# Unrolled FP4 layers with work moved off VectorE, and linear attention with its two rounds overlapped, in a 12-stage transformer kernel

## The edit

Linear attention: the loop becomes one straight order in which the projections of round 1 come ahead of the sums of round 0. All four chunks get statistics, normed values and feature buffers of their own. ScalarE no longer computes the ReLU: VectorE forms the shifted projection and takes its maximum with 0 while it adds the logarithm. The denominator's addition moves into TensorE, as two accumulated matmuls, and a copy of a sum on ScalarE is gone. The output bias is added to x by VectorE ahead of time, in place of one matmul per tile. The outer sequence of VectorE is the last part of the first hunk below.

FP4 layers: the loop becomes one straight order with chunks rounded two ahead. Normalising is moved to ScalarE as two passes (subtract the mean, multiply by the inverse deviation). At the end of a chunk, ScalarE copies half the output out of PSUM, and GpSimd adds it to the residual. The work on the chunk past the end is gone. The arithmetic of the rounding is the same nine VectorE operations.

```diff
 class Linear:
     def tensor(self, pe):
...
-                    nc.tensor.matmul(out, K.a_out[:, i, t * P:(t + 1) * P], K.w.a_o, start=True, stop=False)
-                    m = nc.tensor.matmul(out, K.w.ones[0:1, :], K.w.a_bo, start=False, stop=True)
...
+        transpose(0)
+        project(0)
+        transpose(1)
+        project(1)
+        sums(0)
+        out(0)
+        sums(1)
+        out(1)
     def scalar(self, act):
...
+        normed_T(0)
+        act.wait_ge(S.scale_ready, 1)
+        magnitudes(0)
+        values(0)
+        exponentials(0)
+        normed_T(1)
+        logs(0)
+        magnitudes(1)
+        values(1)
+        exponentials(1)
+        logs(1)
     def vector(self, dve):
...
+        def shift(j, n):
+            dve.wait_ge(S.abs_done, 4 * j + n + 1)
+            nc.vector.tensor_scalar(K.a_feat[:, j, n, :], K.bank[2 + n], K.a_scale, K.a_bias[:, n % 2:n % 2 + 1], ALU.mult, ALU.add)\
+                .then_inc(S.shifted, 1)
+        def softplus(j, n):
+            dve.wait_ge(S.log_done, 4 * j + n + 1)
+            dve.wait_ge(S.shifted, 4 * j + n + 1)
+            ch(nc.vector.scalar_tensor_tensor(out=K.a_feat[:, j, n, :], in0=K.a_feat[:, j, n, :], scalar=0.0, in1=K.a_abs[:, j, n, :],
+                                              op0=ALU.max, op1=ALU.add))
...
+        stats(0)
+        stats(1)
...
         normalise(0)
-        loop(dve, 2, body, ch, 2 * LN_STATS_STEPS + 4 + 2 + 5 + 2)
+        normalise(1)
+        stats(2)
+        stats(3)
+        dve.wait_ge(S.scale_ready, 1)
+        shift(0, 0)
+        shift(0, 1)
+        normalise(2)
+        shift(0, 2)
+        shift(0, 3)
+        normalise(3)
+        dve.wait_ge(S.normed_ready, CHUNKS)
+        add_bias(0)
+        add_bias(1)
+        products(0)
+        for n in range(4):
+            shift(1, n)
+        heads(0)
+        add_out(0)
+        products(1)
+        heads(1)
+        add_out(1)
+        dve.wait_ge(S.out_used, CHUNKS)
```

```diff
 class Fp4:
     def gpsimd(self, pool):
-        loop(pool, CHUNKS + 1, lambda k: ln_rstd(self.K, self.S, pool, k))
...
+        def add_out(c):
+            pool.wait_ge(S.out_taken, c + 1)
+            nc.gpsimd.tensor_tensor(K.x_chunk(c), K.f_out, K.x_chunk(c), ALU.add).then_inc(S.out_used, 1)
...
     def scalar(self, act):
+        def centre(c):
+            act.wait_ge(S.mean_ready, c + 1)
+            if c >= 2:
+                act.wait_ge(S.rounded, self.use(c - 2) + 1)
+            for t in range(CT):
+                ch(nc.scalar.activation(K.f_norm[:, c % 2, t * P:(t + 1) * P], K.x_tile(c, t), ACT.Identity, bias=K.f_mean[:, c, t:t + 1]))
+            ch.settle()
+            act.wait_ge(S.rstd_ready, c + 1)
+            for t in range(CT):
+                norm = K.f_norm[:, c % 2, t * P:(t + 1) * P]
+                i = nc.scalar.activation(norm, norm, ACT.Identity, scale=K.f_rstd[:, c, t:t + 1])
+            i.then_inc(S.centred, 1)
...
+        def take_out(c):
+            act.wait_ge(S.out_done, (c + 1) * CT)
+            if c:
+                act.wait_ge(S.out_used, c)
+            nc.scalar.activation(K.f_out, K.bank[1], ACT.Copy, scale=0.5).then_inc(S.out_taken, 1)
...
+        for c in range(CHUNKS):
+            if c + 2 < CHUNKS:
+                centre(c + 2)
+            silu(c, 2)
+            silu(c, 3)
+            if c + 1 < CHUNKS:
+                normed_T(c + 1)
+            hidden_T(c, 0)
+            hidden_T(c, 1)
+            if c + 1 < CHUNKS:
+                silu(c + 1, 0)
+                silu(c + 1, 1)
+            hidden_T(c, 2)
+            hidden_T(c, 3)
+            take_out(c)
     def vector(self, dve):
...
-            dve.wait_ge(S.out_done, (c + 1) * CT + 2)
-            nc.vector.scalar_tensor_tensor(out=K.x_chunk(c), in0=K.bank[1], scalar=0.5, in1=K.x_chunk(c),
-                                           op0=ALU.mult, op1=ALU.add).then_inc(S.out_used, 1)
-            dve.wait_ge(S.out_used, c + 2)
...
-        ln_stats(K, S, dve, ch, 0)
-        normalise(0)
-        for half in range(2):
-            products(0, half)
-        loop(dve, CHUNKS, body, ch, 3 * QUANTISE_STEPS + LN_STATS_STEPS + CT)
+        round_x(0)
+        round_x(1)
+        for c in range(CHUNKS):
+            if c + 2 < CHUNKS:
+                stats(c + 2)
+            products(c, 0)
+            round_half(c, 0)
+            if c + 2 < CHUNKS:
+                round_x(c + 2)
+            products(c, 1)
+            round_half(c, 1)
+        dve.wait_ge(S.out_used, CHUNKS)
```

More of the change, by code:

```diff
@@ L1381, in buffers, with halves @@
     def buffers(K):
[L1382 to L1389, removed]
+        def halves(n):
+            return K.scratch(2 * n * CHUNK).rearrange("p (j i n) -> p j i n", j=2, i=n)
+        K.a_xn, K.a_xT = halves(2), halves(2)
+        K.a_abs, K.a_feat = halves(4), halves(4)
+        K.a_value, K.a_prod, K.a_inv, K.a_num = halves(2), halves(3), halves(2), halves(2)
+        K.a_stats = K.scratch(CHUNKS * CT * 6).rearrange("p (c t s) -> p c t s", c=CHUNKS, t=CT)
+        K.a_moments = K.scratch(CHUNKS * CT * 2).rearrange("p (c t s) -> p c t s", c=CHUNKS, t=CT)
+        K.a_var, K.a_rstd = (K.scratch(CHUNKS * CT).rearrange("p (c t) -> p c t", c=CHUNKS) for _ in range(2))
         K.a_scale = K.scratch(1)
@@ L1397, in gpsimd, with transpose @@
     def gpsimd(self, pool):
-        loop(pool, CHUNKS + 2, lambda k: ln_rstd(self.K, self.S, pool, k))
+        K, S, nc = self.K, self.S, self.K.nc
+        for n in range(CHUNKS):
+            pool.wait_ge(S.var_ready, n + 1)
+            nc.gpsimd.tensor_tensor(K.a_rstd[:, n], K.a_var[:, n], K.half[:, :], ALU.pow).then_inc(S.rstd_ready, 1)
     def tensor(self, pe):
         K, S, nc = self.K, self.S, self.K.nc
-        pe.sem_inc(S.normed_used, 2)
         pe.wait_ge(K.s_load["linear"], 16)
-        def body(j):
+        def transpose(j):
@@ L1406, in body @@
             for i in range(2):
                 pe.wait_ge(S.normed_ready, 2 * j + i + 1)
+                if j:
+                    pe.wait_ge(S.normed_T_ready, i + 1)
                 for t in range(CT):
[L1409 to L1416, removed]
@@ L1427, in body, with project @@
-            m.then_inc(S.out_done, 1)
-        loop(pe, 2, body)
+                    m = nc.tensor.transpose(K.bank[i][:, t * P:(t + 1) * P], K.a_xn[:, j, i, t * P:(t + 1) * P], K.w.ident)
+                m.then_inc(S.normed_T_done, 1)
+        def project(j):
+            for n, (w, i) in enumerate(((K.w.a_q, 0), (K.w.a_k, 0), (K.w.a_q, 1), (K.w.a_k, 1), (K.w.a_v, 0), (K.w.a_v, 1))):
+                pe.wait_ge(S.normed_T_ready, 2 * j + i + 1)
+                if j and n < 4:
+                    pe.wait_ge(S.abs_done, n + 1)
+                    pe.wait_ge(S.shifted, n + 1)
+                elif j:
+                    pe.wait_ge(S.value_ready, n - 3)
+                nc.tensor.matmul(K.bank[2 + n], w, K.a_xT[:, j, i, :], start=True, stop=True).then_inc(S.proj_done, 1)
@@ new lines, in sums @@
+        def sums(j):
+            pe.wait_ge(S.normed_T_ready, 4)
+            if j:
+                pe.wait_ge(S.inverted, 2)
+                pe.wait_ge(S.sums_used, 3)
+            for n, (bank, parts) in enumerate(((0, (0,)), (1, (1, 2)), (2, (1,)), (3, (2,)))):
+                pe.wait_ge(S.products_ready, 3 * j + (1, 3, 3, 3)[n])
+                if not j and n >= 2:
+                    pe.wait_ge(S.abs_done, 4 + n - 1)
+                    pe.wait_ge(S.shifted, 4 + n - 1)
+                for p in parts:
+                    m = nc.tensor.matmul(K.bank[bank], K.w.a_heads, K.a_prod[:, j, p, :], start=(p == parts[0]), stop=(p == parts[-1]))
+                m.then_inc(S.sums_done, 1)
@@ L1442, in body, with magnitudes @@
+        def magnitudes(j):
             for n in range(4):
                 act.wait_ge(S.proj_done, 6 * j + n + 1)
[L1445 to L1448, removed]
+                nc.scalar.activation(K.a_abs[:, j, n, :], K.bank[2 + n], ACT.Abs, scale=K.a_scale, bias=K.a_bias[:, n % 2:n % 2 + 1])\
+                    .then_inc(S.abs_done, 1)
@@ L1454, in body, with values @@
+        def values(j):
             for i in range(2):
                 act.wait_ge(S.proj_done, 6 * j + 5 + i)
[L1456 to L1460, removed]
+                nc.scalar.activation(K.a_value[:, j, i, :], K.bank[6 + i], ACT.Identity, bias=K.w.a_bv).then_inc(S.value_ready, 1)
@@ L1464, in vector, with stats @@
         ch = Chain(dve, S.dve)
+        tt = nc.vector.tensor_tensor
         mul = lambda out, a, b: nc.vector.tensor_tensor(out, a, b, ALU.mult)
-        dve.sem_inc(S.out_used, 1)
+        chunk = lambda n: n // 2 + 2 * (n % 2)
+        def stats(n):
+            for t in range(CT):
+                ch(nc.vector.bn_stats(K.a_stats[:, n, t, :], K.x_tile(chunk(n), t)))
+            ch.settle()
+            for t in range(CT):
+                ch(nc.vector.bn_aggr(K.a_moments[:, n, t, :], K.a_stats[:, n, t, :]))
+            ch.settle()
```

(158 more changed lines are left out.)

158 lines of the change are left out of this document (78 added, 80 removed).

## The program it belongs to

```python
def _layernorm(x): ...                       # mean and variance over the 128 features

# layer 1 attention, on the normed x; the axis that is summed over has length 2
s, b, d = x.shape                            # 2, 1024, 128; 16 heads of 8
scale = math.sqrt(dh) * jnp.exp(beta)
q = softplus(q / scale);  k = softplus(k / scale)
kv = cumsum(k[..., :, None] * v[..., None, :], axis=2)
kn = cumsum(k, axis=2)
out = einsum('bhsk,bhskv->bhsv', q, kv) / einsum('bhsk,bhsk->bhs', q, kn)[..., None]
x = x + out @ Wo.T + bo

# layer 2 feed-forward, twice
def fp4_quant_dequant(x):                    # blocks of 16
    scale = max(max(abs(xb)) / 6, 1e-12)
    return GRID[searchsorted(MID, abs(xb / scale))] * sign(xb / scale) * scale
def fp4_linear(x, w): return fp4_quant_dequant(x) @ fp4_quant_dequant(w).T
x = x + 0.5 * fp4_linear(silu(fp4_linear(x, w_gate)) * fp4_linear(x, w_up), w_down)   # 352 hidden
```

## The kernel as it stood

| what | value |
|---|---|
| median of 3 runs | 2161.99 us (2159.65 to 2162.29) |
| profiled execution: time, span | 2159.89 us, 2158.1 us |
| busy: PE, DVE, ACT, POOL | 75%, 59%, 41%, 13% |
| linear attention: first to last VectorE instruction | 816.4 to 923.1 |
| first FP4 layer, the same (rounding of the weights 1046.7 to 1056.1) | 1046.6 to 1188.4 |
| second FP4 layer, the same | 1441.6 to 1574.1 |
| layer norm statistics of one chunk on VectorE, 1104.9 to 1106.5 | 1.6 us |
| GpSimd adding 128x512 to the residual, in another stage (x4) | 1.26 us each |

### Its profile

The page is one execution under the profiler, slowest core; times in us unless marked ns, Lnnn a source line. Parts: engine busy times, 40 slices in busy tenths (PEclk is TensorE's granted clock), DMA queues, the critical chain, the costliest instruction groups (busy, mean ns, idle before and its releaser), DMA issues. The chain is left out here.

```text
span 2158.1 us, 29447 instructions
## 1 busy us (share of the span) xinstructions
PE 1628.1 (75%) x9531; PEld 1037.4 (48%) x9531; DVE 1270.7 (59%) x2831; ACT 892.8 (41%) x1985; POOL 287.0 (13%) x330
## 2 busy tenths in 40 slices
PE   4894899996792994589554696864475698999967
PEld 3893688885692662356333363643343121222224
DVE  5344555555333665356678584767755786878803
ACT  1661244441471323223111273641133286878852
POOL 3323000001523000000000000000002022221220
PEclk9996999996796996579767797987677698999988
DMA  8320000000311000000000000000002222210000
GB/s 338 102 58 20 1 1 1 1 1 0 106 49 39 1 1 0 0 1 1 0 0 0 0 2 1 0 0 0 0 1 73 62 58 67 57 42 2 2 1 20
DMA packets 47120, 59.89 MB, mean 28 GB/s; under 512 B 4688, under 2 KB 41616, under 8 KB 44688
## 3 DMA queue, kind: packets, MB, share of 16 engines
q1 hardware_dynamic: 42896, 49.87, 7.8%
q0 software_dynamic: 4096, 8.40, 1.3%
HBM read 34.33 MB, written 17.63 MB: 24 GB/s over the span
## 5 line engine op out<-in xcount | busy, mean ns | idle before, releaser
L2647 DVE TENSOR_REDUCE scratch<-psum 128x1 f32<-128x1024 f32 x256 | 300.6, 1219 | 82.9 <-PE psum L2470 82.9
L2607 ACT ACTIVATE scratch<-psum 128x512 f32<-128x512 f32 x512 | 273.0, 599 | 66.3 <-PE psum L2498 65.3
L2498 PE MATMUL psum<-w_moe,scratch 75*128 75x512 bf16 x512 | 164.0, 392 | 13.3 <-DMA w_moe<-dense_max 9.5
L141 POOL TENSOR_TENSOR ln_rstd<-ln_var_eps,minus_half 128x4 f32<-128x4 f32 x38 | 39.6, 1042 | 877.0 <-DVE ln_var_eps L132 726.0
L2511 PE MATMUL psum<-scratch 128*32 128x512 f32 x1024 | 139.0, 615 | 0.7 <-ACT scratch L2607 0.7
L159 PE MATMUL psum<-w_const,normed 128*128 128x128 f32 x104 | 25.5, 392 | 144.8 <-DVE normed L1566 99.6
L2498 PEld LDWEIGHTS psum<-w_moe,scratch 75*128 75x128 bf16 x512 | 39.8, 97 | 185.2 <-ACT scratch L2607 128.2
L420 ACT ACTIVATE scratch<-psum,w_moe 128x128 f32<-128x128 f32 x368 | 105.5, 369 | 41.4 <-PE psum L347 41.3
L2469 PE MATMUL psum<-scratch,w_moe 64*128 64x512 bf16 x256 | 91.6, 412 | 23.6 <-DVE scratch L2647 13.0
L850 ACT ACTIVATE scratch<-psum 128x512 f32<-128x512 f32 (+1 forms) x88 | 50.7, 595 | 135.9 <-PE psum L756 82.8
L1009 DVE COPY scratch<-psum 128x512 f32<-128x512 f32 x64 | 44.0, 687 | 104.6 <-PE psum L736 104.5
(11 more groups left out here) (352 smaller groups left out, 3559.6 us busy)
## 6 DMA issues: line engine op xcount, KB each, us to landing
moe_out<-scratch SPq DMA_DIRECT2D x8, 512.0 KB, 3.9
dense_parts<-scratch SPq DMA_DIRECT2D x8, 384.0 KB, 3.7
w_moe<-dense_parts SPq DMA_DIRECT2D x16, 192.0 KB
scratch<-dense_parts SPq DMA_DIRECT2D x16, 192.0 KB
moe_slots<-residual SPq DMA_DIRECT2D x2, 1472.0 KB, 15.2
w_window<-in_window SPq DMA_DIRECT2D x1, 2372.5 KB, 14.2
w_routed<-in_routed SPq DMA_DIRECT2D x1, 2248.0 KB, 18.4
w_moe<-in_moe SPq DMA_DIRECT2D x1, 2133.0 KB, 9.2
```

The costliest lines, as they stand in the source:

```text
L2498: nc.tensor.matmul(K.bank[4 + e % 3], K.e_key[rows, n, h, kt * P:(kt + 1) * P], K.e_query[rows, n, h, half * CHUNK:(half + 1) * CHUNK], st ...
L2607: nc.scalar.activation(K.e_prob[:, g % 2, h, :], K.bank[4 + (QUAD * g + h) % 3], ACT.Exp, scale=E_D ** -0.5)\
L2647: nc.vector.tensor_reduce(K.e_max[:, w % 2, column:column + 1], K.psum[:, 2 * (at % 2) * CHUNK:2 * (at % 2 + 1) * CHUNK], AXX, ALU.max, ne ...
```

## Timing with the edit

Change in run time: -6.0%.

| | before | after |
|---|---|---|
| median | 2162.14 us (2159.65 to 2165.21, 4 runs) | 2032.34 us (2027.61 to 2033.21, 4 runs) |
| ratio | | 0.9395, 95% interval 0.9376 to 0.9414 |
| profiled execution: time, span | 2159.89, 2158.1 us | 2027.61, 2025.8 us |

What follows compares the result with a forecast made beforehand. The prediction took VectorE's in-order stream and its waits to bound all three stages. Savings of 37 and 36 us in the FP4 layers and 45 in linear attention gave 118 us, or 2044, taken as 2048 us, range 2034 to 2072.

Steps and rivals of the forecast that it cites:

- the wait for the logarithms: Linear attention: a wait of about 13.9 us recurring in two rounds would be paid in full once only.
- The FP4 layers: VectorE's remaining work, waits and end make 105 us for the first layer against 141.8, and 96 for the second against 132.5.
- 2 us of inner waits: FP4 layer: allowance for waits left, as being two chunks ahead should hide gate, up and SiLU behind roundings.
- The term for the end: FP4 layer: after the last rounding, a ScalarE copy and GpSimd's 1.26 us follow, about 5.7 us in all.
- Linear attention: The stage in its new order would end at 62 us against 106.7, which is 45 us less.
- The walk: Linear attention: first product at about 22 us, first reciprocal at 29, second round's products at 43, end at 62.
- The margin: Whole kernel: small waits not seen beforehand raise the forecast from 2044 to 2048 us.
- the sum of 2044: Whole kernel: the savings in the three stages sum to 118 us, giving 2044 us.
- The rival: FP4 layers: ScalarE's longer queue holds up TensorE, 16 halves wait some 8 us each, adding 128 us, about 2172; slower 0.02.

## Review

### Why it came out so, and where the prediction missed

The main cause of the gain is that VectorE no longer waits. Before, its in-order stream in the three stages stood still for 130 us of 383; after, for 31 of 258. Its idle time gives 99 of the 126 us by which the three stages shrank, and its busy time 26. With both moves off VectorE undone in the FP4 layers and the new order kept, the kernel was still 125.0 us faster than before, against 129.8 for the whole change. The parts that were run one by one come to some 62 of the 126 us, if their stage times may be added up (40.6 in the FP4 layers, 21.0 in the attention); how the rest divides is argued from the waits only.

*Direction and mechanism.* The prediction said that VectorE's stream and its waits set the end, and that the new order takes waits out. That held. It let the wait for the logarithms, 13.9 us, be paid in full once; other work filled even that one. The waits for the logarithms in linear attention fell from 26.9 to 1.5 us and those for the output from 23.7 to 3.1; in the first FP4 layer 12.4 us for the output, 8.1 for the products and 5.6 for the inverse deviation are gone, and the end, from the last rounding to the next stage, is 6.9 us long.

*The FP4 layers.* The prediction summed VectorE's roundings, products and statistics, 2 us of inner waits and a longer end to 105 and 96 us; the layers took 104.2 and 96.7, counted up to the next stage's first instruction. The term for the end (5.7 us from the last rounding to the end of the add) measured 6.4. Of the 2 us allowed for inner waits none was needed in the first layer and 1.1 in the second. The allowance covered something else that the prediction hadn't seen: six times, GpSimd's add held up a VectorE operation by 0.94 us. The timelines of the two engines in the first layer show three of these:

```profile
1044.61 1.37 POOL L1720 TENSOR_TENSOR residual<-scratch,residual 128x512 f32<-128x512 f32 x1 [2.62 <-ACT scratch L1839]
1066.40 1.84 POOL L1720 TENSOR_TENSOR residual<-scratch,residual 128x512 f32<-128x512 f32 x1 [20.43 <-ACT scratch L1839]
1080.71 1.57 POOL L1720 TENSOR_TENSOR residual<-scratch,residual 128x512 f32<-128x512 f32 x1 [12.47 <-ACT scratch L1839]
```

```profile
1044.88 1.47 DVE L1657 TENSOR_SCALAR scratch<-scratch 128x704 f32<-128x704 f32 x1
...
1058.37 0.53 DVE L1657 TENSOR_SCALAR scratch<-scratch 128x704 f32<-128x704 f32 x1
...
1067.15 1.84 DVE L1661 TENSOR_TENSOR scratch<-scratch 128x704 f32<-128x704 f32 x1
...
1075.39 0.89 DVE L1661 TENSOR_TENSOR scratch<-scratch 128x704 f32<-128x704 f32 x1
...
1081.19 1.47 DVE L1657 TENSOR_SCALAR scratch<-scratch 128x704 f32<-128x704 f32 x1
```

The operations that start while GpSimd adds take 1.47 and 1.84 us; the same ones elsewhere take 0.53 and 0.89. Both forms suffer, a one-input operation and one with two inputs. The Trainium skill, "SBUF — State Buffer", section "Who interferes with whom", says that the two engines' shared pair of ports is an exclusive lock: whoever issues first has it for the whole instruction, and the other fully blocks. The trace agrees in direction, both ways. GpSimd starts 0.27 us earlier at 1044.61 and ends at 1045.98, and VectorE's operation ends 0.37 us behind it, a little less than the 0.53 it takes elsewhere. The add at 1066.40 starts 0.18 us behind a VectorE operation of 0.89 us and takes 1.84 us, where the last add of the layer, with VectorE idle, takes 1.26. So giving GpSimd the add saved VectorE four adds of 0.69 us per layer, 2.8 us, and cost it three times 0.94, also 2.8.

*Linear attention is the step that failed.* The prediction walked VectorE through the new order: first product at 22 us from the start of the stage, first reciprocal at 29, second round's products at 43, end at 62. Measured were 19.3, 25.3, 39.9 and 56.7. So 2.7 of the 5.3 us were gone before the first product, 1.0 went up to the first reciprocal, the stretch to the second round's products took 0.6 longer, and the last one 2.2 less. The mis-sized term is the time up to the first product, and in it TensorE's projections. The walk's terms aren't written out, but 22 us is also where VectorE's first sum of features stood before (838.39 less 816.41); it stands at 17.9 now. The twelve passes of the first round took 7.73 us before and 5.98 after:

```profile
826.37 7.73 PE L1415 MATMUL psum<-scratch,w_linear 128*128 128x512 f32 x12 [0.69 <-ACT scratch L1441]
```

```profile
822.82 5.98 PE L1431 MATMUL psum<-scratch,w_linear 128*128 128x512 f32 x12
...
832.13 5.42 PE L1431 MATMUL psum<-scratch,w_linear 128*128 128x512 f32 x12 [0.91 <-ACT scratch L1477]
```

These 1.8 us count: ScalarE's exponentials stand behind its copy of the last projection, and that copy still waited 0.17 us for TensorE. At the old price the first product would stand at some 21 us, an estimate (19.3 and 1.8). The second round's passes took 5.42 us, but no wait of VectorE hangs on them. The other 3.5 us of the miss, 2.2 of them behind the second round's first product, weren't separated. Apart from the price, the new order itself starts the projections 6.2 us into the stage, where they started at 10.0 before: VectorE takes both chunks' statistics first and no longer waits twice 1.1 us for the inverse deviation, and the projections wait for one chunk's copy and not for two.

TensorE's groups in the stage, before and after, give the mean of a pass (projections, output, bias, sums; then projections, sums, output) and the idle time ahead of them:

```profile
L1415 PE MATMUL psum<-scratch,w_linear 128*128 128x512 f32 x24 | 14.8, 783 | 1.4 <-ACT scratch L1441 1.4
L1425 PE MATMUL psum<-w_linear,scratch 128*128 128x128 f32 x32 | 12.7, 501 | 26.3 <-DVE scratch L1465 26.3
L1426 PE MATMUL psum<-w_linear,w_const 1*128 1x128 f32 x32 | 12.7, 497 | 0.0
L1420 PE MATMUL psum<-scratch,w_linear 128*128 128x512 f32 x12 | 10.3, 1027 | 18.0 <-DVE scratch L1465 18.0
```

```profile
L1431 PE MATMUL psum<-scratch,w_linear 128*128 128x512 f32 x24 | 11.4, 626 | 0.9 <-ACT scratch L1477 0.9
L1445 PE MATMUL psum<-scratch,w_linear 128*128 128x512 f32 x20 | 11.3, 702 | 3.9 <-DVE scratch L1516 3.9
L1457 PE MATMUL psum<-w_linear,scratch 128*128 128x128 f32 x32 | 6.5, 364 | 13.4 <-DVE scratch L1516 13.3
```

The granted clock of the stage rose from 0.60 to 0.81 of full speed, that is from mostly the lower level, 1.2 GHz, to mostly the higher, 2.4 GHz. During the first round's projections it rose from 0.70 to 0.90. Before, TensorE sat idle 26 us ahead of the output matmuls and 18 ahead of the sums; after, 13.4 and 3.9. The same instructions with longer gaps, in the run with the rounds one after the other, got 0.75 in the stage, and the second round's projections took 8.04 us in place of 5.42. The Trainium skill, "TensorE: Matmul & The Clock Gate", Part 1, "What's actually happening", says that "the default state is throttled, and activity releases the throttle", and the stage clocks of 0.60, 0.75 and 0.81 go that way. The run with the bias back on TensorE doesn't fit as simply: TensorE was busy for 45.4 of its 64.2 us, against 32.0 of 56.7 in the changed kernel, and got 0.75. Why isn't shown. A walk at the old price thus misses that in a reordered stage the matmuls themselves can get shorter.

*The margin, on top.* Four us were added to the sum of 2044 for waits not seen. One of 1.1 us came, in the second FP4 layer. The sum of 118 us fell 12 short of the measured 129.8, the forecast of 2048 was 16 off, and the measured 2032.3 lies 1.7 below the range, whose lower side allowed only 14 us. The stage times explain 8 us of the 12: 5.6 in the attention (50.3 measured against 44.7), 1.4 and 0.7 in the FP4 layers. The rest lies outside the changed stages. In the two traces these stages are 6.6 us shorter after, but runs that leave them alike differ as much: the stage between the FP4 layers took 249.4 us in the changed kernel, 251.6 with the moves undone, 252.3 with the bias on TensorE and 252.6 before. So I don't count that as an effect of the change.

*What each part is worth.* Overlapping the attention's rounds: 12.7 us of its stage. Taking the bias off TensorE: 7.6 us, since eight more passes stand behind the last product of each round: these took 2.1 us as eight and 5.8 us as sixteen, both at a granted clock of 0.50, and the two waits for the output grew from 1.6 to 5.3 us each. Leaving out the dead work: 8 and 11 us in the FP4 layers and 0.7 in the attention, where it had filled a wait for the sums. Adding the output later than its own chunk: 9.1 and 10.6 us. The moves off VectorE: 1.4 and 0.6 us. What else is in the attention's 50 us (all chunks normalised ahead, the ReLU off ScalarE, the denominator summed in TensorE, outputs released chunk by chunk) and in the FP4 layers (rounding two chunks ahead) wasn't run alone and is argued from the waits only.

*The rival.* The prediction's way to be slower was a ScalarE queue that holds up TensorE and makes each half wait 8 us. VectorE waited for ScalarE only once inside the two FP4 layers, 1.1 us ahead of the second layer's first rounding, although ScalarE's busy time in the first layer rose from 22.0 to 31.8 us, in a stage of 104.

### What to carry to other kernels

For an in-order engine, list its waits by what ended them and ask of each whether later work, already independent, can stand in front of it; here VectorE's idle time fell by 99 us, while the moves to other engines gave 2 us of stage time in the two FP4 layers. Don't count dead work by its duration: where a wait follows it, as in the attention, 4.8 us of it taken out gave 0.7. When a new order closes TensorE's gaps, work the sum out once at the old time per matmul and once at that of a stretch with the higher granted clock, and widen the faster side of the range rather than add a margin to the sum.

### What the runs showed of the hardware that was not expected

- GpSimd's 128x512 add and VectorE get in each other's way. Six VectorE operations, three in each FP4 layer, took 0.94 to 0.95 us longer than their usual 0.53 or 0.89, and GpSimd's add took 1.37 to 1.84 us beside them, against 1.26 with VectorE idle.
- One matmul with a single row of weights (a bias against ones) cost a pass as long as a full one: 497 ns in the mean before, against 501 ns for the output matmul of 128 rows beside it.
